# Order of ScalarE's exponentials, and the experts' biases as operands of silu and gated product

### Which function is being tuned?

```python
# layer 1: scan over time, 256 channels x 16 states
dA = exp(einsum('bld,dn->bldn', dt, A))
h = dA_t * h + dB_t * u_t ;  y_t = einsum('bdn,bn->bd', h, c_t)

# layer 2: experts, top 2 of 8, I = 336
for e in range(E):
    h = x @ W1[e] + b1[e]
    a, g = split(h, 2)
    act = a * silu(g)
    out = out + cw[:, e:e+1] * (act @ W2[e] + b2[e])
```

### Which lines change?

In ScalarE's step, the copies of the scan's carried state and the exponential of half 1 come first, and then the exponential of half 0 of the *next* step; the other copies, and the silus, follow. The six bias products of each tile are gone. Once per sequence TensorE makes a table of biases by channel and tile ("b1", six small products into a side bank), ScalarE copies it to `b1_col`, and silu and gated product take their biases from its columns, so each is cut into three instructions of 128 columns. To make room, `x2n` (attention's normalized input) now shares the memory of `num`.

```diff
+        b1_col = sb("b1_col", [IC, 2, 2 * NJ, NTL])
-        x2n = sb("x2n", [P, NT, D])
+        x2n = num.rearrange("p (t d) -> p t d", d=D)
...
             for i, k in batches_at(t, D_E):
+                first += [(n, i) for n in {1: ("b1",)}.get(k, ())]
...
             def experts(i, k):
+                if k == 2:
+                    S.activation(b1_col[:, i % 2, :, :],
+                                 filled(act, "b1", i)[0:IC, 0:2 * NJ * NTL].rearrange("p (n j) -> p n j", j=NTL),
+                                 ACT.Copy).then_inc(has_read("b1", i), 1)
...
             def experts_silu(i, k):
...
-                    S.activation(sg[:, j % 2, :], gate, ACT.Silu).then_inc(silu_ready, 1)
+                    for n in range(NJ):
+                        at = slice(n * TR, (n + 1) * TR)
+                        last = S.activation(sg[:, j % 2, at], gate[:, at], ACT.Silu, bias=b1_col[:, i % 2, NJ + n, p_:p_ + 1])
+                    last.then_inc(silu_ready, 1)
...
             for t in range(STEPS):
+                for b, k in parts_at(t, 1):
+                    if 0 <= k < N:
+                        keep_state(b, k)
                 for b, k in parts_at(t, 0):
+                    if 0 <= k < N:
+                        decays(b, k, 1)
+                for b, k in parts_at(t, -1):
                     if 0 <= k < N:
                         decays(b, k, 0)
...
-                for b, k in parts_at(t, 1):
-                    if 0 <= k < N:
-                        keep_state(b, k)
-                for b, k in parts_at(t, 0):
-                    if 0 <= k < N:
-                        decays(b, k, 1)
...
             def gate_up(i, k):
...
-                which = sel[:, i % 2, p_:p_ + 1].to_broadcast([BK, TR])
...
-                        mm(o_, w1_s[:, j % W1R, at:at + IC], tokens, start=True, stop=False)
-                        last = mm(o_, bias_s[:, at:at + IC], which, start=False, stop=True)
+                        last = mm(o_, w1_s[:, j % W1R, at:at + IC], tokens, start=True, stop=True)
...
+                elif name == "b1":
+                    pe.wait_ge(sel_ready, b + 1)
+                    pe.wait_ge(bias_split, 10)
+                    for n in range(2 * NJ):
+                        last = mm(bank[0:IC, n * NTL:(n + 1) * NTL], bias_s[:, n * IC:(n + 1) * IC], sel[:, b % 2, :],
+                                  start=True, stop=True)
...
             def gated(i, k):
...
-                    V.tensor_tensor(act_s[:, j % AR, :], up, sg[:, j % 2, :], ALU.mult).then_inc(act_ready, 1)
+                    for n in range(NJ):
+                        at = slice(n * TR, (n + 1) * TR)
+                        last = V.scalar_tensor_tensor(
+                            out=act_s[:, j % AR, at], in0=up[:, at], scalar=b1_col[:, i % 2, n, p_:p_ + 1],
+                            in1=sg[:, j % 2, at], op0=ALU.add, op1=ALU.mult)
+                    last.then_inc(act_ready, 1)
```

More of the change, by code:

```diff
@@ L789, in experts_silu @@
                 if k in TILE_AT:
-                    j = i * NTL + TILE_AT.index(k)
+                    p_ = TILE_AT.index(k)
+                    j = i * NTL + p_
                     act.wait_ge(gate_done, j + 1)
+                    if p_ == 0:
+                        after_read(act, "b1", i)
                     if j >= 2:
@@ L927, in gate_up @@
                     after_read(pe, f"xg{g}", i)
-                if p_ == 0:
-                    pe.wait_ge(sel_ready, i + 1)
-                    pe.wait_ge(bias_split, 10)
-                which = sel[:, i % 2, p_:p_ + 1].to_broadcast([BK, TR])
                 tokens = xgT[:, (i * NG + g) % 2, p_ % GRP * TR:(p_ % GRP + 1) * TR]
@@ L1299, in gated @@
                 if k - 1 in TILE_AT:
-                    j = i * NTL + TILE_AT.index(k - 1)
+                    p_ = TILE_AT.index(k - 1)
+                    j = i * NTL + p_
                     dve.wait_ge(silu_ready, j + 1)
@@ L1304, in gated @@
                         wait_outputs_of(dve, j - AR)
-                    V.tensor_tensor(act_s[:, j % AR, :], up, sg[:, j % 2, :], ALU.mult).then_inc(act_ready, 1)
+                    if p_ == 0:
+                        after_read(dve, "b1", i)
+                    for n in range(NJ):
[4 more added lines that the diff above has]
+                    last.then_inc(act_ready, 1)
             def combine(i, k):
```

### Where does the old version spend its time?

One profiled execution on the slowest core, in us unless ns is written; L12 is line 12 of the kernel. 1 busy time (PEld: TensorE's weight loads), 2 busy tenths in 40 slices (PEclk: granted clock), 3 DMA queues, 4 the chain that ended last, 5 costly groups with the idle time before them and its releaser, 6 DMA issues. The chain is left out here.

```text
span 1177.2 us, 14533 instructions
## 1 busy us (share of the span) xinstructions
PE 861.5 (73%) x4024; PEld 563.0 (48%) x4024; DVE 799.6 (68%) x1741; ACT 637.7 (54%) x1007; POOL 710.9 (60%) x619
## 2 busy tenths in 40 slices
PE   4286786855788998778789977668868798725364
PEld 2032332421346766534557653345767788513254
DVE  5478979886867867677877787995635554656501
ACT  1467374572388889549668864244625364313331
POOL 3697878769866557987847587756106631443133
PEclk9698797986889999888889988678979799756577
DMA  9545434336434666745446555332666465100020
GB/s 283 113 123 127 125 105 123 98 98 178 115 112 119 202 185 192 214 119 149 118 137 177 150 172 184 94 94 81 203 203 200 135 173 168 54 24 12 20 69 27
DMA packets 135377, 155.26 MB, mean 132 GB/s; under 512 B 16070, under 2 KB 85823, under 8 KB 135169
## 3 DMA queue, kind: packets, MB, share of 16 engines
q1 hardware_dynamic: 128208, 138.83, 41.5%
q0 software_dynamic: 7088, 15.51, 4.1%
HBM read 134.35 MB, written 23.25 MB: 134 GB/s over the span
## 5 line engine op out<-in xcount | busy, mean ns | idle before, releaser
L559 POOL TENSOR_TENSOR ring<-chan,ring 128x512 f32<-128x512 f32 x256 | 322.8, 1279 | 167.8 <-DVE ps L1178 89.6
L917 PE MATMUL ps<-ring,consts_s 128*128 128x512 f32 x512 | 299.2, 716 | 83.1 <-POOL ring L567 82.9
L668 ACT ACT_TABLE_LOAD x175 | 224.5, 1283 | 57.4 <-PE ps L957 16.6
L707 ACT ACTIVATE ps<-chan,neg_a 128x512 f32<-128x512 f32 x256 | 175.7, 690 | 135.0 <-DVE ring L1186 66.4
L939 PE MATMUL ps<-xgT,w_s 128*112 128x128 f32 x1104 | 202.8, 310 | 49.1 <-DVE act_s L1305 25.4
L917 PEld LDWEIGHTS ps<-ring,consts_s 128*128 128x128 f32 x512 | 108.6, 228 | 214.3 <-POOL ring L567 110.7
L939 PEld LDWEIGHTS ps<-xgT,w_s 128*112 128x112 f32 x1104 | 168.1, 191 | 73.6 <-issue 31.5
L567 POOL TENSOR_TENSOR ring<-ring 128x512 f32<-128x512 f32 x128 | 164.7, 1287 | 0.4
L940 PE MATMUL ps<-sel,bias_s 72*112 72x128 bf16 x552 | 127.7, 231 | 0.0
L1178 DVE TENSOR_TENSOR_SCAN ring<-ps,carry,ring 128x512 f32<-128x512 f32 x64 | 81.9, 1280 | 65.1 <-ACT ps L707 35.9
L1178 DVE TENSOR_TENSOR_SCAN ring<-ps,ring 128x512 f32<-128x512 f32 x64 | 78.0, 1218 | 47.0 <-ACT ps L707 37.3
(11 more groups left out here) (231 smaller groups left out, 1187.5 us busy)
## 6 DMA issues: line engine op xcount, KB each, us to landing
ring<-bc_scratch SPq DMA_DIRECT2D x128, 512.0 KB, 5.7
w_s<-in_w SPq DMA_DIRECT2D x92, 336.0 KB, 3.8
w_s<-in_w SPq DMA_DIRECT2D x92, 168.0 KB, 4.6
xg<-token_scratch SPq DMA_DIRECT2D x20, 256.0 KB, 5.6
expert_scratch<-yo SPq DMA_DIRECT2D x20, 256.0 KB, 5.8
dispatch_scratch<-ring POOLq DMA_DIRECT2D x1, 2064.0 KB, 10.7
chan<-dispatch_scratch SPq DMA_DIRECT2D x8, 258.0 KB, 2.8
res<-in_x SPq DMA_DIRECT2D x8, 256.0 KB, 13.3
```

The lines of the kernel that those rows point to most:

```text
L559: G.tensor_tensor(bx[:, g % UR, :], dtu[:, b % 2, h, :], bc[:, m % BCR, 0, :], ALU.mult)\
L668: S.preload_act_table_set(which)
L707: S.activation(dA[:, h, :], dt[:, b % 2, h, :], ACT.Exp, scale=neg_a[:, h, n:n + 1])\
L917: mm(yacc[:, h, :], ident, hc[:, (b * N + n) % CR, h, :], start=False, stop=(n == N - 1)).then_inc(acc_done, 1)
```

### How fast was the old version?

| | before |
|---|---|
| median of 3 runs | 1182.13 us (1174.69 to 1183.57) |
| the profiled execution: time, span | 1178.96 us, 1177.2 us |
| granted TensorE clock, mean | 0.837 |
| busy: TensorE (PE) | 861.5 us, 73% |
| busy: weight loads (PEld) | 563.0 us, 48% |
| busy: VectorE (DVE) | 799.6 us, 68% |
| busy: ScalarE (ACT) | 637.7 us, 54% |
| busy: GpSimd (POOL) | 710.9 us, 60% |
| ScalarE table loads | 175, 224.5 us |

### Faster or slower?

The edit cost 1.0% of the run time.

The changed kernel is slower by one per cent: a median of 1191.72 us (4 runs, 1185.12 to 1196.27) against 1179.60 us for the kernel before (4 runs), a ratio of 1.0101 with a 95% interval of 1.0063 to 1.0139. The profiled execution of the changed kernel is the fastest of its four, so the two profiles differ by 6.0 us of span where the medians differ by 12.1.

What follows compares the result with a forecast made beforehand. Where experts run, TensorE was taken as the fullest engine, with ScalarE coming close to the limit beside the scan. 1182 - 15 (beside the scan) - 25 (after it) - 7 (order) = 1135 us, range 1100 to 1175.

Steps and rivals of the forecast that it cites:

- The size of TensorE's relief as work: First-layer bias matmuls on TensorE: 552 taken out at 0.11 us each, 61 us of its time.
- What it is worth: TensorE's time where experts run: 15 us credited beside the scan, 25 of the other 30 after it.
- ScalarE has room after the scan: Expert tiles after the scan: ScalarE, 48% busy, has room for longer silus, so 25 us are credited.
- The price per tile: Silu in three instructions: about 0.42 us more per tile on ScalarE, 39 us in all; VectorE's gated product something like it.
- The order: First half's exponential one step early shortens VectorE's waits ahead of scans; a tenth of 73 us credited, 7 us.
- the way to the other side: ScalarE's copies queue behind waiting exponentials, holding up side banks; 39 us of silus paid in full: about 1200 us; slower 0.10.

Runs made afterwards that it cites:

- the biases' half: Against the changed kernel, ScalarE's old order put back; biases as operands, three instructions each, no first-layer bias matmuls, shared memory kept: 1185.02 us, 1.0038 of the kernel before.

### Why was the prediction wrong?

The forecast was 1135 us, faster by 4%, and the kernel became slower by 1%. The main cause: what TensorE saved was worth 13 us, not the 40 forecast for it net of its price, and that price, the silu and gated product in three instructions each, was 15 us. With the bias matmuls left out and nothing in their place the kernel took 0.9890 times the time before; with silu and gated product cut and the matmuls kept, 1.0126. ScalarE's new order, for which a gain of 7 us was forecast, cost 6.5 us (1.0055 alone). The three ratios multiply to 1.0070, within the interval of the 1.0101 measured (1.0063 to 1.0139).

- **The size of TensorE's relief as work.** 552 bias matmuls go, and 0.11 us for each, 61 us in all, was forecast. TensorE's busy time fell by 46 us in the changed kernel and by 47 us with the matmuls alone left out. The size was roughly right.
- **What it is worth: the step that failed.** The forecast took TensorE, 91% busy beside the scan and 85% behind it, for the limit, and credited 15 us beside the scan and 25 behind it. Without the matmuls, and with nothing dearer elsewhere, the whole kernel gained 13 us; in one trace of each, the tiles of the two sequences beside the scan got 3.8 us shorter and those of the two behind it 12.4. In the second sequence's tiles TensorE went from 137.9 to 127.9 us busy while that stretch stayed at 161 us: its wait for the gated product grew instead (13.8 to 21.2 us), and its granted clock was lower (0.88 for 0.92). A tile goes round a loop, gate bank, silu, gated product, up bank, and beside the scan round ScalarE's list of two table loads (1.28 us each), two exponentials and a silu. In the one step followed in the changed kernel, that list filled 6.6 of the 7.3 us from silu to silu; that it sets the pace of the other steps is argued, not shown. A busy share says how full an engine is, not that the others wait for it. The Trainium skill, "Trainium Kernel Development and Optimization", section "Best Practices", advises not to judge the distance to TensorE's limit by matmul busy time, and names the share of peak arithmetic and the weight loads' busy share as better signs; here the stretch with 91% in matmuls had 64% in weight loads, and the one with 85% had 78%. Most of the time given back when the matmuls were left out came behind the scan, where the weight loads' share is the larger, so the trace agrees as far as it goes.
- **ScalarE has room after the scan.** That was the reason for the 25 us behind the scan. ScalarE had idle time, 48% busy, but the silu stands in the loop. In one close pair of tiles after the change, the silu began 0.92 us after the tile's first product and took 0.88, and the next tile's products began 0.14 us after it: 1.94 us from tile to tile. The same pair was 1.87 us apart before, when TensorE with its bias matmuls was busy all that time, 1.55 without them and 2.20 with the silu's cut alone. One bound was traded for another of the same length. Idle time of an engine doesn't make its latency free.
- **The price per tile.** 0.42 us more per silu was forecast, 0.39 measured (0.49 to 0.88). The size was right, but it was set only against what TensorE gives, not put on the path as a cost of its own. With the silu's cut alone, the bias matmuls kept, the kernel took 1.0119 times the time before. The Trainium skill, "ScalarE: Activation LUTs", section "What ACT_TABLE_LOAD costs", states a fixed part per activation, dearer with a bias from a column, and some overlap between neighbours; the trace agrees: 365 ns for 128 columns, 490 ns for 384 without a column, and three in a row in 0.88 us instead of 1.10.
- **The order.** A gain of 7 us was forecast, because the first half's exponential would stand ready for its scan. VectorE did wait 56 us less ahead of its scans in the changed kernel. But the step that was missing is that this exponential itself waits for VectorE's scan of the step before, and ScalarE's copies, on which TensorE's side banks depend, now stood behind it. With the order alone, ScalarE's wait for that scan rose from 60 to 103 us, and the 49 us that VectorE no longer waited ahead of its scans came back in other waits, as its idle time in all (377.6 us before, 385.2) shows. The forecast named the queueing copies, with the longer silus, as the way to the other side, at about 1200 us; that was nearest to what came, though the silus were not paid in full (15 us with both cuts, not 39). With the copies put ahead of the exponential again, and all else of the new order kept, the time was 0.9972 of before instead of 1.0055, so the exponential's place ahead of the copies is shown to be the cost; that it acts through the side banks is not shown.

What stays open: 0.9890 and 1.0126 multiply to 1.0015, and the biases' half as a whole measured 1.0038 (1.0012 to 1.0064); whether the rest comes from the bias table and the shared memory of the normalized input, or is noise, was not tried. Nor was it separated whether the silus' cut or their bias column costs the 0.39 us. And the kernels without bias matmuls ran at a lower mean granted clock (0.83 for 0.84), so the 13 us are what the matmuls' absence gave at that clock; what the clock took is open.

### What carries over to other kernels?

Before crediting work taken off the fullest engine, walk the loop around the buffer that it fills and add up what the others do in it; where there is one bank, its reader's latency counts as much as its writer's work, and moving a cost from writer to reader can gain nothing. Three instructions in place of one are to be counted at their own measured length: the silu took 0.88 us in three with a bias column, 0.49 in one. And in a list run in order, put what waits for another engine behind what others wait for, not ahead of it: here the same new order was worth 0.83% of the time more with the copies ahead of the waiting exponential.

### What did the runs show of the hardware?

A switch of ScalarE's table cost the load and nothing besides: 1.28 us for each of 175 loads, and behind 173 of them the next activation began within 0.05 us, mostly at 0.01 (in the changed kernel: load at 414.39, silu at 415.68; load at 410.11, exponentials at 411.41). The Trainium skill, "ScalarE: Activation LUTs", section "What ACT_TABLE_LOAD costs", adds a drain of about 1.4 us to the load at each switch; the load agrees, 1283 ns there and here, the drain isn't seen in this trace, and the measurement decides.
